# Text encoder's first projections and scores issued inside the token stage

**Profiler page.** The page is one execution under the profiler, slowest core; times in us unless marked ns, Lnnn a source line. Parts: engine busy times, 40 slices in busy tenths (PEclk is TensorE's granted clock), DMA queues, the critical chain, the costliest instruction groups (busy, mean ns, idle before and its releaser), DMA issues. The chain is left out here.

```text
span 1452.0 us, 19389 instructions
## 1 busy us (share of the span) xinstructions
PE 1234.9 (85%) x7198; PEld 855.2 (59%) x7198; DVE 769.5 (53%) x1935; ACT 509.3 (35%) x1121; POOL 247.1 (17%) x248
## 2 busy tenths in 40 slices
PE   5885689898989898998749989896189999999991
PEld 3653345555556464645434545454179999999991
DVE  2787354747565665647273554554454555645530
ACT  1121234343333434342213444332054453544520
POOL 2001010101010110101020003223302322323332
PEclk9896779999999999999779999996589999999996
DMA  3154000004000300000024001111224444344324
GB/s 81 30 167 103 10 2 1 1 1 106 1 1 1 106 1 1 1 1 1 0 93 190 23 12 44 38 41 56 81 57 107 85 88 108 67 107 99 65 25 104
DMA packets 57724, 76.39 MB, mean 53 GB/s; under 512 B 11360, under 2 KB 51552, under 8 KB 57056
## 3 DMA queue, kind: packets, MB, share of 16 engines
q1 hardware_dynamic: 44080, 57.94, 13.7%
q0 software_dynamic: 11904, 15.31, 6.3%
q10 hardware_dynamic: 1648, 1.90, 0.4%
HBM read 49.62 MB, written 28.66 MB: 54 GB/s over the span
## 5 line engine op out<-in xcount | busy, mean ns | idle before, releaser
L1782 POOL DMA_INDIRECT mixed_rows<-shared,token_of x64 | 105.4, 1646 | 288.7 <-DMA mixed_rows<-shared,token_of 202.9
L919 DVE TENSOR_REDUCE neg_max<-banks 128x8 f32<-128x1024 f32 x64 | 78.2, 1221 | 138.3 <-PE banks L583 138.3
L1822 PE MATMUL banks<-w_proj_hi,gelu_hi 128*120 128x256 f32 x512 | 144.2, 282 | 1.2 <-DVE shared L1876 1.2
L1822 PE MATMUL banks<-w_proj_hi,gelu_lo 128*120 128x256 f32 x512 | 143.2, 280 | 0.0
L1822 PE MATMUL banks<-w_proj_lo,gelu_hi 128*120 128x256 f32 x512 | 142.8, 279 | 0.0
L1910 DVE TENSOR_TENSOR gelu_lo<-gelu_raw,gelu_hi 128x480 fp32r<-128x480 f32 x128 | 84.3, 659 | 88.4 <-ACT gelu_hi L1859 88.4
L1857 ACT ACTIVATE gelu_raw<-banks 128x480 f32<-128x480 f32 x128 | 71.6, 559 | 167.1 <-issue 159.1
L814 ACT ACTIVATE probsT<-banks 128x512 f32<-128x512 f32 x128 | 69.5, 594 | 162.5 <-PE banks L609 162.5
L679 PE MATMUL banks<-h1T,w 128*128 128x512 f32 x256 | 120.2, 615 | 4.5 <-ACT h1T L818 4.5
L690 PE MATMUL banks<-w,ff1T 128*128 128x256 f32 x512 | 120.2, 384 | 0.0
L690 PEld LDWEIGHTS banks<-w,ff1T 128*128 128x128 f32 x512 | 93.9, 190 | 17.9 <-issue 4.9
(11 more groups left out here) (238 smaller groups left out, 2242.1 us busy)
## 6 DMA issues: line engine op xcount, KB each, us to landing
w<-in_L_txt_W SPq DMA_DIRECT2D x8, 1024.0 KB, 8.6
w_raw<-in_L_ffn_c_fc SPq DMA_DIRECT2D x8, 1024.0 KB, 6.8
w_raw<-in_L_ffn_c_proj SPq DMA_DIRECT2D x8, 1024.0 KB, 8.4
dispatched<-zero_rows SPq DMA_DIRECT2D x4, 1950.0 KB, 12.6
shared<-dispatched SPq DMA_DIRECT2D x16, 487.5 KB, 4.8
mixed_rows<-hidden SPq DMA_DIRECT2D x24, 128.0 KB, 1.8
tok_x<-in_x SPq DMA_DIRECT2D x8, 256.0 KB, 3.5
out<-mixed_rows SPq DMA_DIRECT2D x2, 768.0 KB, 7.5
```

Of the source, the lines that this page charges most:

```text
L919: ch.link(nc.vector.tensor_reduce(out=NM[:], in_=ps[:, BA:BA + 2, :].rearrange("p b (i l) -> p (b i) l", i=4), op=ALU.max, axis=AX.X, nega ...
L1782: pool.indirect_dma_start(out=s["acc"], out_offset=bass.IndirectOffsetOnAxis(ap=TI[:, n % RING, t:t + 1], axis=0), in_=YO[:, n % 2, t, :], ...
L1822: last = nc.tensor.matmul(ps[0:CT, 5 + t % 2, 0:D], GH[x][:, h, m, t * CT:(t + 1) * CT], PJ[e % 2][y][:, m, :], start=((m, x, y) == (0, 0, ...
```

**Starting point.**

| | before |
|---|---|
| median of 3 runs | 1453.79 us (1452.72 to 1454.41) |
| the profiled execution's own time | 1453.79 us |
| its span in the profile | 1452.0 us |
| TensorE busy, mean granted clock | 1234.9 us (85%), 0.924 |
| VectorE, ScalarE, GpSimd busy | 769.5, 509.3, 247.1 us |
| token stage, text stage up to the first row maximum | 0 to about 137.3 us, 137.3 to 157.65 us |

**Computes.**

```python
# token encoder, per batch: projections, mixing, output projection, layer norm
ek = exp(k); y = sigmoid(q) * (ew @ (ek * v)) / (ew @ ek)
h_tok = layernorm(y @ out_w + out_b + flatten(x)) * ln_g + ln_b
# text encoder
h = emb[x_txt] + positional_encoding(n, D)          # (8, 128, 256)
for each of 4 layers:
    Q, K, V = heads(h @ Wq), heads(h @ Wk), heads(h @ Wv)   # 16 heads of 16
    out = softmax(Q @ K.T / sqrt(16)) @ V
    h = layernorm(h + out @ Wc) * g1 + e1
    h = layernorm(h + relu(h @ W1 + b1) @ W2 + b2) * g2 + e2
```

**Modification.** The text stage's constants, position add and the first step's transpositions, values, keys, queries and first scores are issued inside the token stage; their buffers are allocated ahead of both stages. The position add moves from VectorE (one instruction) to GpSimd (one for each batch). The first step's keys are copied out of the banks by ScalarE instead of VectorE. The attention weights' load moves from the start of the text stage to between the loads of text layers 0 and 1. The same instructions are taken out of the text stage.

```diff
# token stage, loads
-            for p in range(2):
-                load_text_layer(sp, s, p, p)
+            load_text_layer(sp, s, 0, 0)
+            load_attn(sp, s)
+            load_text_layer(sp, s, 1, 1)
# token stage, GpSimd, behind the gathers and ahead of the reciprocal roots
+            pool.memset(NMP[:], 0.0).then_inc(txt["ones_set"], 1)
+            pool.memset(VA[:, :, :, :, KD:], 1.0).then_inc(txt["ones_set"], 1)
+            pool.wait_ge(txt["sw_emb"], 16 * B)
+            for b in range(B):
+                row = Hs[:, b * TPB + 2, :]
+                nc.gpsimd.tensor_tensor(out=row, in0=row, in1=K[:, C_PE:C_PE + D], op=ALU.add).then_inc(txt["emb_ready"], 1)
# token stage, TensorE
+            def text_columns(j):
+                for c in range(DC):
+                    last = nc.tensor.transpose(ps[:, j, c * P:(c + 1) * P], Hs[:, j * TPB + 2, c * P:(c + 1) * P], ident)
+                last.then_inc(txt["h_tr"], 1)
+            def text_values(j):
+                pe.wait_ge(txt["ht_done"], START + j + 1)
+                for c in range(DC):
+                    last = nc.tensor.matmul(ps[:, j, 0:D], hT[:, c, j * P:(j + 1) * P], TW["qkv"][:, c, 2, :], start=(c == 0), stop=(c == DC - 1))
+                last.then_inc(txt["v_mm"], 1)
+            def text_keys(dc):
+                pe.wait_ge(txt["v_done"], START + G)
+                for c in range(DC):
+                    last = nc.tensor.matmul(ps[:, 2 + dc, :], TW["qkv"][:, c, 1, dc * P:(dc + 1) * P], hT[:, c, :], start=(c == 0), stop=(c == DC - 1))
+                last.then_inc(txt["qk_mm"], 1)
...
-            for t in range(B):
-                if t + 1 < B:
-                    project(t + 1, 0)
-                    project(t + 1, 1)
+            for t in range(B - 2):
+                project(t + 1, 0)
+                project(t + 1, 1)
                 y_columns(t, 0)
                 y_columns(t, 1)
                 out_project(t, 0)
-                if t + 1 < B:
-                    mix(t + 1, 0)
+                mix(t + 1, 0)
                 out_project(t, 1)
-                if t + 1 < B:
-                    mix(t + 1, 1)
+                mix(t + 1, 1)
+            project(B - 1, 0)
+            project(B - 1, 1)
+            y_columns(B - 2, 0)
+            y_columns(B - 2, 1)
+            out_project(B - 2, 0)
+            pe.wait_ge(txt["emb_ready"], START + B)
+            pe.wait_ge(txt["w_loaded0"], START + 192)
+            pe.wait_ge(g["ekv_done"], START + 2 * B)
+            for j in range(G):
+                text_columns(j)
+            mix(B - 1, 0)
+            out_project(B - 2, 1)
+            text_values(0)
+            text_values(1)
+            mix(B - 1, 1)
+            y_columns(B - 1, 0)
+            text_values(2)
+            text_values(3)
+            y_columns(B - 1, 1)
+            out_project(B - 1, 0)
+            text_keys(0)
+            out_project(B - 1, 1)
+            text_queries(0)
+            text_keys(1)
+            text_queries(1)
+            text_scores()
# token stage, ScalarE: the last batch and the text's copies
+            def text_keys_out(dc):
+                act.wait_ge(txt["qk_mm"], START + 2 * dc + 1)
+                kt = ps[:, 2 + dc, :].rearrange("p (g l) -> p g l", g=G)
+                for e in range(2):
+                    last = nc.scalar.activation(K2[:, dc, :, e, :], kt, ACT.Copy, scale=K[:, C_EO + e:C_EO + e + 1])
+                last.then_inc(txt["k2_done"], 1)
+                nc.scalar.activation(KT[:, dc, :], ps[:, 2 + dc, :], ACT.Copy).then_inc(txt["k_done"], 1)
...
+            for j in range(G):
+                text_columns_out(j)
+            text_values_out(0)
+            text_values_out(1)
+            columns_out(B - 1, 0)
+            text_values_out(2)
+            text_values_out(3)
+            columns_out(B - 1, 1)
+            for dc in range(DC):
+                text_keys_out(dc)
+                text_queries_out(dc)
# token stage, VectorE, ahead of the chain that makes the text's row numbers
+            nc.vector.tensor_copy(identB[:], ident).then_inc(txt["aids_ready"], 1)
+            for c in range(DC):
+                nc.vector.tensor_copy(SEL[:, c, :], K[:, C_SC + c:C_SC + c + 1].to_broadcast([P, P])).then_inc(txt["aids_ready"], 1)
# text stage, VectorE
-            k_out(0, 0)
-            k_plain(0, 0)
+            dve.wait_ge(g["ones_set"], START + 2)
             row_max(0, 0)
-            k_out(0, 1)
-            k_plain(0, 1)
```

More of the change, by code:

```diff
@@ L143, in program @@
                            w2=shared(txt_mem, f"w_2{p}", [P, MC, D], F32), vec=shared(txt_mem, f"w_vec{p}", [P, 5, D], F32), b1=shared(txt_mem, f"w_b1{p}", [P, MC], F32)) for p in range(2)]
+        s["txt_first"] = dict(identB=shared(txt_mem, "ident_bf", [P, P], BF16),
+                              SEL=shared(txt_mem, "shift_rows", [P, DC, P], BF16),
+                              hT=shared(txt_mem, "hT", [P, DC, 4 * P], F32),
+                              QT=shared(txt_mem, "qT", [P, DC, 4 * P], F32),
+                              Q2=shared(txt_mem, "qT_masked", [P, DC, 4, 2, P], F32),
+                              KT=shared(txt_mem, "kT", [P, DC, 4 * P], F32),
+                              K2=shared(txt_mem, "kT_masked", [P, DC, 4, 2, P], F32),
+                              VA=shared(txt_mem, "v_ones", [P, 2, 4, H, 2 * KD], F32),
+                              NMP=shared(txt_mem, "shift_parts", [P, 4, 32], BF16))
         for f, made in built:
@@ L238, in tok_phase @@
     txt = s["txt_phase"]
+    TW = s["txt_w"][0]
+    identB, SEL, hT, QT, Q2, KT, K2, VA, NMP = (s["txt_first"][x] for x in ("identB", "SEL", "hT", "QT", "Q2", "KT", "K2", "VA", "NMP"))
+    G = 4
+    BQ = (4, 5)
     blk = nc.Block()
@@ L324, in _, with text_queries, text_score, text_scores @@
                 mix(0, tt)
-            for t in range(B):
-                if t + 1 < B:
-                    project(t + 1, 0)
-                    project(t + 1, 1)
+            def text_columns(j):
[12 more added lines that the diff above has]
+                last.then_inc(txt["qk_mm"], 1)
+            def text_queries(dc):
+                for c in range(DC):
+                    last = nc.tensor.matmul(ps[:, BQ[dc], :], TW["qkv"][:, c, 0, dc * P:(dc + 1) * P], hT[:, c, :], start=(c == 0), stop=(c == DC - 1))
+                last.then_inc(txt["qk_mm"], 1)
+            def text_score(i):
+                r = 32 * i
+                return nc.tensor.matmul(ps[:, i % 2, (i // 2) * 256:(i // 2 + 1) * 256], QT[r:r + 32, 0, 0:P], K2[r:r + 32, 0, 0, :, :].rearrange("p e l -> p (e l)"), start=True, stop=True)
+            def text_scores():
+                pe.wait_ge(txt["q_done"], START + 1)
+                pe.wait_ge(txt["k2_done"], START + 1)
+                for i in (2, 3):
+                    last = text_score(i)
+                last.then_inc(txt["strips_mm"], 1)
+                pe.wait_ge(txt["strips_mm"], START + 1)
+                for i in (0, 1):
+                    last = text_score(i)
+                last.then_inc(txt["s_mm"], 1)
+            for t in range(B - 2):
+                project(t + 1, 0)
+                project(t + 1, 1)
                 y_columns(t, 0)
@@ L361, in _, with text_columns_out, text_values_out, text_queries_out @@
                 exps(0, lt)
[L362 to L365, removed]
+            def text_columns_out(j):
+                act.wait_ge(txt["h_tr"], START + j + 1)
+                nc.scalar.activation(hT[:, :, j * P:(j + 1) * P], ps[:, j, 0:D].rearrange("p (c l) -> p c l", c=DC), ACT.Copy).then_inc(txt["ht_done"], 1)
+            def text_values_out(j):
+                if j == 0:
+                    act.wait_ge(txt["ones_set"], START + 2)
+                act.wait_ge(txt["v_mm"], START + j + 1)
+                nc.scalar.activation(VA[:, 0, j, :, 0:KD], ps[:, j, 0:D].rearrange("p (h k) -> p h k", k=KD), ACT.Copy).then_inc(txt["v_done"], 1)
+            def text_keys_out(dc):
[5 more added lines that the diff above has]
+                nc.scalar.activation(KT[:, dc, :], ps[:, 2 + dc, :], ACT.Copy).then_inc(txt["k_done"], 1)
+            def text_queries_out(dc):
+                act.wait_ge(txt["qk_mm"], START + 2 * dc + 2)
+                nc.scalar.activation(QT[:, dc, :], ps[:, BQ[dc], :], ACT.Copy, scale=float(KD) ** -0.5).then_inc(txt["q_done"], 1)
+                for e in range(2):
+                    last = nc.scalar.activation(Q2[:, dc, :, e, :], ps[:, BQ[dc], :].rearrange("p (g l) -> p g l", g=G), ACT.Copy, scale=K[:, C_EOQ + e:C_EOQ + e + 1])
+                last.then_inc(txt["q2_done"], 1)
+            for t in range(B - 1):
+                exps(t + 1, 0)
+                exps(t + 1, 1)
                 columns_out(t, 0)
                 columns_out(t, 1)
+            for j in range(G):
[9 more added lines that the diff above has]
+                text_queries_out(dc)
         @blk.vector
@@ L458, in txt_phase @@
     W = s["txt_w"]
```

(6 more changed lines are left out.)

**Estimate beforehand.** Bound by a cross-engine chain, not TensorE's throughput: the first row maximum comes 15.4 us earlier, 0.7 more for keys, 1.3 off for the clock, a shift of 14.8 us to 1439.0 us; range 1434.5 to 1443.5.

**Effect.** Faster: a run takes 1.4% less time than it did.

The changed kernel takes 1433.49 us in the median of 4 runs (1431.19 to 1435.54), against 1453.26 us (1452.33 to 1454.41): a ratio of 0.9863, 95% interval 0.9844 to 0.9883. The profiled execution took 1432.08 us, with a span of 1430.1.

What follows compares the result with a forecast made beforehand.

Steps and rivals of the forecast that it cites:

- the path: Last token result to the text's first row maximum: a cross-engine chain of about 20 us; maximum 15.4 us earlier.
- the early adds and constants: Position add and constants of the text stage: moved far forward, off the path to the first row maximum.
- the price of filling the tail: Token tail: inserted transpositions delay mix and gate of the last batch by about 2.2 us; the rest fits the gaps.
- The rest of the sum: Behind the token tail: three half-steps of about 1.95 us and two scores, 7.2 us; first maximum about 0.6 later.
- 142.2: Forecast start in us of the text's first row maximum, 15.4 us earlier than before.
- The deduction for the clock: Token tail and text's start: 1.3 us taken off the gain for granted clocks of 0.66 and 0.79.
- the sentence for a slower kernel: Token tail: inserted matmuls find no gap, run at clock 0.5, maximum at 161.5, time 1457.7 us; slower 0.03.
- The keys: Text's first step: second half of the keys no longer behind the first row maximum on VectorE, some 0.7 us more.
- 14.8: Whole kernel: forecast shift in us, expected to reach the end because nothing later reads a different order.

**Why the prediction was wrong: the right path, but a gain too small.**

**Main cause.** The changed kernel is 19.8 us faster because the first row maximum of the text, which gates everything behind it, starts at 139.33 us instead of 157.65. The runs split these 18.3 us in three. With only the constants, memsets, position add and loads made early, it starts at 154.08: 3.6 us. With the text's first matmuls also issued in the token stage, with ScalarE's key copies, but behind its last matmul, it starts at 147.82: 6.3 us more, as they run from 131.74 us on, while VectorE normalises alone (to 136.78) and the stage changes. With the same matmuls placed between the token matmuls it starts at 139.33: 8.5 us more, the largest part. Another 2.45 us come inside the first of the text's eight steps (63.36 us from its first row maximum to that of step 2 before, 60.91 after). The sum is 20.8 us at step 2. The median shows 19.8.

**Right: the path.** The forecast said that some 20 us between the last token result and the first row maximum hang on a chain across engines while TensorE has gaps, and that the change takes most of them. It also took the early adds and constants as off the path: with them alone the token stage ended at 137.23 us instead of 137.02, so they cost at most 0.2 us there.

**The step that failed: the price of filling the tail.** The forecast charged the token tail 2.2 us for the inserted transpositions and put its last projection's end at 134.4 us. Measured, it is 132.01, 0.2 us earlier than before: 2.4 us too many. Before the change TensorE stood half idle in the tail, at a granted clock (the column behind the five engines) of 0.55 and 0.50:

```profile
125.00:130.00 5.00, 2.40 (x7) 1.50 (x6) 3.64 (x6) 0.77 (x2) 0.00 (x0) 0.55 0.00 0
130.00:135.00 5.00, 2.05 (x4) 1.18 (x4) 3.59 (x11) 0.00 (x0) 0.69 (x1) 0.50 0.00 0
```

The last two projections took 1.91 and 2.05 us there. With the text's matmuls in between, the clock stayed at 1.00 and they took 1.03 us each. There was a delay, but a smaller one: the last gated half of the tokens was ready at 128.07 us instead of 127.08, 1.0 us later and not 2.2 (before the change, then behind it):

```profile
126.66 0.42 DVE L386 TENSOR_TENSOR tok_y<-banks,tok_den 128x256 f32<-128x256 f32 x1
...
127.62 1.91 PE L306 MATMUL banks<-tok_outw,tok_yT 128*128 128x256 f32 x4
```

```profile
127.65 0.42 DVE L501 TENSOR_TENSOR tok_y<-banks,tok_den 128x256 f32<-128x256 f32 x1
```

From there to the end of the last projection it took 3.94 us instead of 5.11, so the inserted work paid for itself. That it is the filling and not what the matmuls compute was shown by the old kernel with matmuls of the same shapes that nothing reads at these places: its projections took 1.03 us as well, and this last stretch 3.95 us. Its token stage ended 1.5 us earlier, of which 0.4 came ahead of that stretch, in an execution whose clock stood higher before the first added matmul ran. The Trainium skill, in "TensorE: Matmul & The Clock Gate" (What's actually happening), says that a gate passes TensorE's clock at half or full rate by how busy the engine was of late; the trace agrees, with 0.50 in the tail with gaps and 1.00 in the filled one.

**The rest of the sum.** Behind the last projection the forecast had 7.2 us of queries, keys and scores; at full clock they took 6.55 (132.01 to 138.56). From there to the row maximum it had 0.6, and 0.77 was measured; ScalarE's last copy, which the change of stage waits for, ends 0.38 us ahead of it. Together with the tail this makes the 2.9 us by which 142.2 missed 139.33.

**The deduction for the clock.** The forecast took off 1.3 us for low clock in the tail and the text's start. There was no such loss: it read the clock of the old order (0.66 and 0.79) as a property of the stretch, when it followed from the idle time that the change removes. The same sign error stands in the sentence for a slower kernel, which priced the inserted matmuls at half clock.

**The keys.** The forecast had 0.7 us for VectorE's key copies behind the first row maximum; up to the second row maximum 1.6 us went (4.97 us instead of 6.54). With half of the keys put back on VectorE these 1.6 us were lost again (6.55): TensorE's first matmuls then waited 1.69 us for the copy. With ScalarE's copies, but at a lower clock (0.61 in this stretch instead of 0.85), the kernel with its text matmuls behind the last token matmul took 5.62, so the copies alone are worth 0.9 to 1.6 us. ScalarE did them in otherwise idle time, since the first row maximum came no earlier with half of them taken away from it (139.61 us): 0.60 us for a plain one of 128x512, 0.68 for a masked one. The Trainium skill, in "ScalarE: Activation LUTs" (What ACT_TABLE_LOAD costs), gives 186 ns plus 0.833 ns per element and about 93 ns for each scale or bias read from memory; for 512 elements that is an estimate of 0.61 and 0.71 us, and the trace is within 0.03 us.

**A gain that the forecast didn't have.** From the second row maximum to step 2 another 0.9 us went (55.94 us instead of 56.82), in code that is the same. It can't be put down to the keys: in six kernels this stretch took 54.7 to 57.1 us, in the order of its granted clock (0.82 to 0.73), and a kernel whose keys VectorE copied as before is among the shortest (54.76). It is luck as far as the forecast goes.

These corrections close the account at step 2: 14.8 + 2.9 + 0.9 for the keys + 0.9 for the stretch behind them + 1.3 for the clock = 20.8, against 20.77 in the trace.

**Left open.** Why the clock came back sooner in some of these first steps was not tried. The medians show 1 us less than step 2, but no loss need be sought there: the two profiled executions differ by 21.7 us (1453.79 and 1432.08), and the four runs of the changed kernel are spread over 4.4 us. From the text's last normalisation to the experts' first matmul six traces show 310.3 to 318.3 us in code that is the same; two in which that stretch begins at nearly the same time (717.6 and 719.2 us) differ by 7.7. What moves it was not tried, and effects of 1 to 2 us can't be told apart in the medians.

**What to carry to other kernels.**

In a stage whose TensorE waits in short gaps, independent matmuls placed into the gaps can be free or better, since they also hold the clock under the matmuls that are already there (here 1.0 us of delay against 1.2 us won back); price them from rows at full clock, and don't subtract the low clock of the old order with its gaps. At the border of two stages look for work of the later one that needs nothing of the earlier, and put it between the earlier one's instructions rather than behind them: here that order alone was worth 8.5 us. When the copies behind a matmul wait on a busy engine, giving them to an idle one is worth up to most of their length: here 0.9 to 1.6 us of the 2.1 us that VectorE took for them. Before a difference in a later stretch is put down to a change, look at its granted clock in every run.

**What the runs showed of the hardware.**

In the old kernel with 6.7 us of matmuls added ahead of its last projection that nothing reads (1.04, 1.89, 1.89 and 1.88 us), the last two projections took 1.03 us each instead of 1.91 and 2.05, and its token stage ended 1.5 us sooner than without them, 1.2 of them in that last stretch. The higher clock didn't last over the change of stage: after it the stretch from 140 to 145 us ran at 0.66 (0.50 without the added matmuls), and the text's start took 20.6 us as before. The changed kernel's first text step still ran at a clock of 0.50 from 145 to 160 us, where TensorE waits for VectorE and ScalarE in each slot (1.60 and 0.72 us in the slot from 144.3 us on).
